# Joining the mixing phase and the expert phase of a two-phase kernel in one block

### Which function is being tuned?

```
x  = x + tanh(g_xattn) * mixing(layernorm(x), ctx, lens)      # 64 batches x 512 tokens x 512
     # mixing: rmsnorm, h @ W_in (512x512) + depooled patches gathered per token
xn = layernorm(x)                                            # all 32768 tokens
top 2 of 8 experts per token; each expert takes its first 1024 tokens (CAPACITY)
for e in range(8):
    a = xin @ W[e];  b = xin @ V[e]                          # 1024x512 @ 512x1024
    y = a * (b * sigmoid(b)) @ W_out[e]                      # 1024x1024 @ 1024x512
    x[tok] += tanh(g_ffn) * prob * y
```

### Which lines change?

Both phases become one block. What expert 0 needs first (token pairs loaded, transposed, split and summed; the first unit's weights summed and split) is put between the tiles of batches 61 to 63, pair by pair, in SBUF that the mixing phase has done with: buffers of both phases are laid out from two sides, and each step waits for the semaphore that gives its room back. The token operand is stored pair by pair, so that a matmul reads it in four pieces of 128. At an expert's start the weights of the lists are made after the units, and in a unit VectorE makes the sum `u2` before it splits the next unit's weight sums. The diff below leaves out changes of indentation, functions that only move, and the layout of single buffers.

```diff
 # layout of the tokens in phase two
-        t_hi = sb("t_hi", [P, 7, QC, HALF], F32R)
-        t_lo = sb("t_lo", [P, 7, QC, HALF], F32R)
+        t_room = sb("t", [P, PAIRS, 2, 7, QC, P], F32R, "right")
+        t_hi, t_lo = t_room[:, :, 0], t_room[:, :, 1]
...
-                                     (t_hi[:, b, c, :], t_lo[:, b, c, :]), fresh and c == 0, c == QC - 1)
+                                 (t_hi[:, :, b, c, :], t_lo[:, :, b, c, :]), fresh and c == 0, c == QC - 1)
 # mix, sync, gathered_batch(b, k)
+                if b == BATCH - 3:
+                    eng.wait_ge(shared.lists_done, 1)
+                    eng.wait_ge(sumsq_ready, BATCH)
+                    eng.wait_ge(patch_ready, BATCH - 1)
+                    prologue.load_first_pair(eng, 0)
+                    prologue.load_first_pair(eng, 1)
+                if b == BATCH - 2:
+                    prologue.load_first_pair(eng, 2)
+                if b == BATCH - 1:
+                    prologue.load_first_pair(eng, 3)
 # mix, gpsimd, quiet_batch(b, k)
+                if b == BATCH - 3:
+                    eng.wait_ge(sumsq_ready, BATCH)
+                    eng.wait_ge(patch_ready, BATCH - 1)
+                    prologue.sum_weights(eng, 0)
+                if b == BATCH - 2:
+                    prologue.lo_token_sums(eng, 0)
+                if b == BATCH - 1:
+                    prologue.lo_token_sums(eng, 1)
+                    prologue.lo_token_sums(eng, 2)
+                    prologue.sum_weights(eng, 1)
 # mix, tensor, quiet_batch(b, k), after the products of tile t
+                    if (b, t) == (BATCH - 3, 3):
...
+                        prologue.turn_pair(eng, 0, 0)
+                    if (b, t) == (BATCH - 2, 2):
+                        prologue.turn_pair(eng, 0, 1)
+                    if (b, t) == (BATCH - 1, 0):
+                        prologue.turn_pair(eng, 0, 2)
+                    if (b, t) == (BATCH - 1, 1):
+                        eng.wait_ge(gated_ready, BATCH - FIRST_GATHERED)
+                        prologue.turn_pair(eng, 0, 3)
 # mix, scalar, quiet_batch(b, k), after norm_tile of tile t
+                    if (b, t) == (BATCH - 2, 0):
+                        prologue.hi_tokens(eng, 0, 0)
+                    if (b, t) == (BATCH - 2, 3):
+                        prologue.hi_tokens(eng, 0, 1)
+                        prologue.hi_token_sums(eng, 0, 0)
+                    if (b, t) == (BATCH - 1, 1):
+                        prologue.hi_token_sums(eng, 0, 1)
+                        prologue.hi_tokens(eng, 0, 2)
+                    if (b, t) == (BATCH - 1, 2):
+                        prologue.hi_tokens(eng, 0, 3)
+                        prologue.hi_weights(eng, 0)
+                    if (b, t) == (BATCH - 1, 3):
+                        prologue.hi_token_sums(eng, 0, 2)
+                        prologue.hi_token_sums(eng, 0, 3)
 # mix, vector, quiet_batch(b, k), after lo_tile of tile t
+                    if (b, t) == (BATCH - 2, 1):
+                        prologue.lo_tokens(eng, 0, 0)
+                    if (b, t) == (BATCH - 2, 2):
+                        prologue.sum_tokens(eng, 0, 0)
+                    if (b, t) == (BATCH - 1, 0):
+                        prologue.sum_tokens(eng, 0, 1)
+                    if (b, t) == (BATCH - 1, 1):
+                        prologue.lo_tokens(eng, 0, 2)
+                    if (b, t) == (BATCH - 1, 2):
+                        prologue.sum_tokens(eng, 0, 2)
+                        prologue.lo_tokens(eng, 0, 3)
+                    if (b, t) == (BATCH - 1, 3):
+                        prologue.sum_tokens(eng, 0, 3)
+                        prologue.lo_weights(eng, 0)
...
                     add_tile(n, b // GROUP, k, t)
                     if b > FIRST_GATHERED:
                         add_gathered(b - 1, (k - 1) % GROUP, t)
+                    if (b, t) == (BATCH - 2, 3):
+                        prologue.lo_tokens(eng, 0, 1)
                 if end:
+                    prologue.lo_token_sums(eng, 3)
                     for t in range(TPB):
                         add_gathered(b, k, t)
+                    hold(eng, summed, TPB * (BATCH - FIRST_GATHERED), shared.over)
 # experts, new waits (those for the room of the pairs)
+        def hi_tokens(eng, e, p):
...
+                if p == 1:
+                    eng.wait_ge(shared.patch_ready, BATCH)
+                    eng.wait_ge(shared.x1_ready, TPB * (BATCH - 2))
+                if p == 2:
+                    eng.wait_ge(shared.x1_ready, TPB * (BATCH - 1))
+                if p == 3:
+                    eng.wait_ge(shared.x1_stored[0], DMA * (BATCH // GROUP))
+                if p >= 2:
+                    eng.wait_ge(t_sum_lo_ready, p - 1)
...
+        def hi_weights(eng, unit):
+
+            eng.wait_ge(shared.x1_stored[1], DMA * (BATCH // GROUP))
+            hi_weight_sums(eng, unit, V_UNIT)
+            hi_weight_blocks(eng, unit, 1, 0, V_UNIT)
 # experts, sync
-                for p in range(PAIRS):
-                    for t in (p, p + PAIRS):
-                        eng.dma_start(h[:, t, 0:D], tok_rows[0][:, t, 0:D]).then_inc(first_tok_loaded[p], DMA)
+            eng.wait_ge(shared.over, 1)
+            eng.wait_ge(turned, PAIRS)
             load_quarter(eng, io, wv_raw[1], 0, 1, wv_loaded[1])
             eng.dma_start(list_expert[:], io["c_list_expert"]).then_inc(const_loaded, DMA)
             for e in range(EXPERTS):
                 eng.dma_start(lists[:, e].rearrange("p (t w) -> p t w", w=META), meta[e]).then_inc(const_loaded, DMA)
 # experts, scalar, split_out(e, chunk)
                 eng.wait_ge(o_loaded, DMA * (HC * e + chunk + 1))
                 if chunk == 0:
                     wait_count(eng, lowered, ET * e)
+                if not later(e):
+                    eng.wait_ge(shared.over, 1)
                 eng.activation(o_hi[:, chunk, :], o_raw[:], ACT.Copy).then_inc(o_hi_ready, 1)
 # experts, vector, body(e, last), one unit
-                            if not ends:
-                                split_sums(unit + 1, 1 - m)
...
                         combine(unit, m, "u2", u2, 1, p1, "p6", None)
                         if not ends:
-                                split_first(unit + 1, next_q, 1 - m)
+                            lo_weight_sums(eng, unit + 1, 1 - m)
                         combine(unit, m, "u4", into["c22"], 2, u2, "p5", "u2")
+                        if q == QUARTERS - 1 and m == W_UNIT:
+                            split_h(e, 0, 0)
                         if not ends:
-                                split_last(unit + 1, next_q, 1 - m)
+                            lo_weight_first(eng, unit + 1, next_q, 1 - m)
+                            lo_weight_last(eng, unit + 1, next_q, 1 - m)
                         combine(unit, m, "c22", into["c22"], 3, into["c22"], "p7", "u4")
...
+                if later(e):
+                    hold(eng, new_ready, ET * e, passed)
+                else:
+                    weigh_lists()
```

More of the change, by code:

```diff
@@ L329, in judged, with turns @@
             return not isinstance(g, int) or g >= ROUTED - 1
[L331 removed]
+        def turns(eng, turn, quiet_batch, after, closing):
             for g in range(ROUTED):
@@ new lines, in sync @@
+                with eng.Fori(ROUTED, LAST) as g:
+                    turn(g)
+                load_first_quarter()
+                turn(LAST, last=True)
+                eng.wait_ge(shared.lists_done, 1)
+                eng.wait_ge(shared.over, 3)
+                for p in range(ET // 2):
+                    prologue.load_first_pair(eng, p)
+            with eng.Else():
+                for i in range(1, GROUP):
+                    eng.wait_ge(plug_loaded[i], DMA * (ROUTED + 1))
+                for b in range(GROUP * ROUTED, BATCH):
+                    if b == GROUP * LAST:
+                        load_first_quarter()
+                    gathered_batch(b, b % GROUP)
@@ new lines, in turn, with quiet_batch @@
+                            depool(b + 1, k + 1)
+                        mix_tile(n, b, k, t, lambda: route_step(b, k, t) if routing else None)
+                if routing and judged(g):
+                    hold(eng, flag_ready, g - ROUTED + 2, passed)
+            def quiet_batch(b, k):
+                for t in range(TPB):
+                    n = TPB * b + t
+                    end = b == BATCH - 1
+                    if not (end and t == TPB - 1):
+                        turn_tile(n + 1, (t + 1) % 2)
+                    if t == TPB - 1 and not end:
+                        depool(b + 1, k + 1, quiet=True)
+                    if b < FIRST_GATHERED:
+                        mix_tile(n, b, k, t, lambda: None)
+                    else:
+                        project(n, t, lambda: None, last=True)
+                    if (b, t) == (BATCH - 3, 3):
+                        eng.wait_ge(r_copied, TPB * (GROUP * ROUTED - 2) - 1)
```

(299 more changed lines are left out.)

1923 lines of the change are left out of this document (849 added, 1074 removed).

### Where does the old version spend its time?

How to read it: one execution, slowest core, us unless ns; L and a number is a source line. 1 busy time by engine, 2 the same in 40 slices (tenths; PEclk the granted TensorE clock), 3 DMA queues, 4 the chain that set the end, 5 groups by cost and what they waited for, 6 DMA issues and landing times. The chain is left out here.

```text
span 2063.0 us, 31312 instructions
## 1 busy us (share of the span) xinstructions
PE 1991.7 (97%) x9703; PEld 1633.7 (79%) x9703; DVE 1567.5 (76%) x3224; ACT 954.0 (46%) x1609; POOL 979.1 (47%) x903
## 2 busy tenths in 40 slices
PE   5999999999999999999779999999999999999998
PEld 3888888788888888888668878788888887888776
DVE  7788888788888888888678587776777767677673
ACT  3556565555555555555344334343443434343341
POOL 2145455555555555555364453545535345353532
PEclk9999999999999999999989999999999999999999
DMA  5456653688888888888632323223222332232311
GB/s 150 146 181 232 218 177 109 195 270 271 275 268 265 268 268 276 269 269 278 213 81 82 125 85 108 97 81 127 99 94 86 102 112 97 97 113 77 107 45 67
DMA packets 177200, 334.17 MB, mean 162 GB/s; under 512 B 26480, under 2 KB 61300, under 8 KB 177079
## 3 DMA queue, kind: packets, MB, share of 16 engines
q1 hardware_dynamic: 140428, 231.03, 34.8%
q0 software_dynamic: 33600, 99.92, 14.8%
q10 hardware_dynamic: 3051, 1.73, 0.3%
HBM read 224.20 MB, written 119.05 MB: 166 GB/s over the span
## 5 line engine op out<-in xcount | busy, mean ns | idle before, releaser
L593 PE MATMUL ps_o<-w_hi,xt_hi 128*128 128x512 f32 x1024 | 422.5, 413 | 0.0
L595 PE MATMUL ps_o<-w_hi,xt_lo 128*128 128x512 f32 x1024 | 402.9, 393 | 0.0
L594 PE MATMUL ps_o<-w_lo,xt_hi 128*128 128x512 f32 x1024 | 400.1, 391 | 0.0
L1424 PE MATMUL bank<-t_hi,a_hi 128*128 128x512 f32 x896 | 355.4, 397 | 23.9 <-DVE t_lo L1675 11.7
L1425 PE MATMUL bank<-t_lo,a_hi 128*128 128x512 f32 x896 | 350.4, 391 | 0.0
L1426 PE MATMUL bank<-t_hi,a_lo 128*128 128x512 f32 x896 | 350.2, 391 | 0.0
L731 ACT ACTIVATE xt_hi<-ps_t 128x512 fp32r<-128x512 f32 x256 | 151.9, 593 | 358.2 <-PE ps_t L567 358.2
L894 DVE SCALAR_TENSOR_TENSOR x<-ps_o,gate,x_in 128x512 f32<-128x512 f32 x256 | 191.8, 749 | 116.8 <-PE ps_o L595 87.7
L526 POOL DMA_INDIRECT rows<-pool_dram,plug_rows x188 | 205.0, 1090 | 56.2 <-issue 51.2
L1424 PEld LDWEIGHTS bank<-t_hi,a_hi 128*128 128x128 f32 x896 | 168.9, 188 | 76.4 <-DVE raised L1633 21.3
L595 PEld LDWEIGHTS ps_o<-w_hi,xt_lo 128*128 128x128 f32 x1024 | 192.1, 188 | 43.5
(11 more groups left out here) (171 smaller groups left out, 3690.7 us busy)
## 6 DMA issues: line engine op xcount, KB each, us to landing
x_in<-in_x SPq DMA_DIRECT2D x64, 1024.0 KB
out_x<-x SPq DMA_DIRECT2D x63, 1024.0 KB, 5.2
c_in<-in_ctx SPq DMA_DIRECT2D x64, 308.0 KB
o_raw<-in_W_out SPq DMA_DIRECT2D x64, 256.0 KB, 3.0
tok<-tokens_dram SPq DMA_DIRECT2D x56, 256.0 KB, 2.8
weights<-in_W SPq DMA_DIRECT2D x16, 512.0 KB, 3.5
weights<-in_V SPq DMA_DIRECT2D x16, 512.0 KB, 4.6
wv_raw<-in_W SPq DMA_DIRECT2D x16, 512.0 KB, 3.6
```

The costliest lines, as they stand in the source:

```text
L593: eng.matmul(ps_o[j][:], xt_hi[j][:, own], w_hi[:, c, :], start=c == 0, stop=False)
L594: eng.matmul(ps_o[j][:], xt_hi[j][:, own], w_lo[:, c, :], start=False, stop=False)
L595: mm = eng.matmul(ps_o[j][:], xt_lo[j][:, own], w_hi[:, c, :], start=False, stop=last and c == KC - 1)
L1424: eng.matmul(out, s_hi, m_hi, start=first, stop=False, skip_group_check=True)
```

### How long did it take before?

| what | us |
|---|---|
| median of 3 runs | 2064.3 (2063.93 to 2064.41) |
| profiled execution | 2064.81 |
| its span in the profile | 2063.0 |
| PE busy (share of the span) | 1991.7 (97%) |
| DVE busy | 1567.5 (76%) |
| ACT busy | 954.0 (46%) |
| POOL busy | 979.1 (47%) |

### What was expected?

TensorE was taken to set the end where the change acts. Of 34 us lost between the phases 23 stay, gaining 11; 6 from the units' sums make 17 us, so 2047 us, between 2036 and 2058.

### What happened to the run time?

Run time stayed within half a per cent, up by 0.38%.

| kernel | median us | ratio to the kernel before, 95% interval |
|---|---|---|
| before | 2064.49 | |
| changed | 2071.89 | 1.0038 (1.0028 to 1.0047) |

The change costs 7.4 us. The profiled execution of the changed kernel took 2077.02 us, 5 us above its median: its batches already ran 3.4 us late before batch 61, after low clock in the first 50 us and once at 367 us.

What follows compares the result with a forecast made beforehand.

Steps and rivals of the forecast that it cites:

- the seam: Between the mixing phase and the first expert: about 34 us lost before, 23 us estimated to remain, 11 us gained.
- The strongest way to a slower kernel: Token operand in four pieces: 0.015 us more on each of 2,688 matmuls would cost 40 us, ending at 2087 us.
- 23 us of old and new losses against 34: Between the phases: 23 us put back, against 34 us from the 28.4 us gap, 2.4 of waiting, some 3 of clock.
- The first large gap: Last mixing to first expert matmul, 28.4 us: 4 us put back until VectorE has the last pair and weights.
- the waits and transposes in batches 62 and 63: End of mixing: 3 us for 32 transposes among the matmuls, 2 us of waits from VectorE's added work.
- VectorE's last low sums: Start of the first expert: 1.5 us put back for these sums.
- the first unit's second sum: First expert's first unit: 2.5 us put back again for its sums.
- ScalarE's wait for the first row of W_out: Second unit: row requested behind eight list issues (9.34 us), ScalarE waits ahead of its gates, TensorE waits an estimated 8 us.
- the clock: Between the phases: some 3 us lost before at granted clock 0.89 between 1045 and 1060; 2 us put back.
- The order of the sums: In the units: making the first sum earlier should recover about 6 of TensorE's 8.2 us waiting for VectorE's raised sums.

Runs made afterwards that it cites:

- the three paddings: The changed kernel with paddings of 64 bytes on the left, 32 on the right and 64 ahead of the hidden rows: 2069.93 us (ratio 1.0022).

### Why was the prediction wrong?

The forecast was 2047 us, 17 us faster; the kernel took 2071.9, 7.4 us slower. Three steps lead from the one time to the other, each the difference of two measured kernels. With the new order of VectorE's sums alone, the old kernel gained 1.6 us (2063.1). The joined block with the operands of the expert products at their old distance from each other took 2061.4 us, 1.7 less than that: the gain at the seam, where the same two traces show it (153.3 and 151.6 us from the start of batch 61 to the end of the first expert's input products). The layout that the change really has lost 10.5 us. Each time is known to about 2 us, so the first two steps are not clear of noise by themselves; the third is.

**The main cause was not in the forecast: its sum put a change of the matmuls' pace at nothing, and gave no reason.** It took the pace as given and asked only where TensorE waits. A matmul has a stationary operand, loaded as weights, and a moving one. Laying out both phases from two sides of SBUF moved the two against each other: in the output product the stationary one came to start 64 bytes past the moving one, modulo 512 bytes of a partition, and in the W units (the products with W) 416 bytes past it, where both distances had been zero. A matmul then followed the last after 233.4 instead of about 227 ns, and an output product took 47.5 instead of 46.4 us, eight times. With only small paddings and two small tiles moved, so that these distances were zero again, the changed kernel took 2061.4 us: 10.5 us less. The output products bring 9.7 us of that (47.5 to 46.3 us in each of eight experts); the input products only 0.2 us an expert, since at the faster step the W units wait for VectorE instead. The reverse was shown too: two paddings of 64 bytes alone made the old kernel 10 us slower, 2075.0 us.

**The strongest way to a slower kernel was named with the wrong mechanism.** The forecast feared that a token operand read in four pieces would make matmuls slower, by 15 ns each. The V units (the products with V) read the same four pieces at distance zero and stayed at 228 ns; the output product, which reads one piece, slowed by 6.

**The seam: right mechanism, terms too small.** The forecast put 23 us of old and new losses against 34 and counted on 11. The first large gap did shrink, from 28.4 to 6.15 us (4 forecast). But the waits and transposes in batches 62 and 63 cost 9.8 us (5 forecast), 4.1 of it waits (2 forecast): TensorE stood 3.0 us for VectorE's sums of the second token pair, at the point where the third pair was to be transposed. VectorE's last low sums held TensorE 0.65 us (1.5 forecast), and of the 2.5 us forecast for the first unit's second sum nothing was seen. ScalarE's wait for the first row of W_out, forecast to hold TensorE for 8 us, held it 9.67; with that row requested ahead of the lists the kernel took 2066.0 us, 5.9 less, and the wait was 1.89 us. And the clock was put back at 2 us: TensorE ran at the lower of its levels, 1.2 instead of 2.4 GHz (granted clock 0.50), from 1031.5 to 1039.7 us, after 6.15 us of standing, and from 1061.2 to 1067.0, after 9.67. That is some 17 and 14 matmuls at 0.43 instead of 0.23 us, 6.3 us. Together 9.8 + 6.15 + 0.65 + 9.67 + 6.3 = 32.6 us against 34 in this one execution. The clock's part differs between executions: with the three paddings, 7 instead of 14 matmuls behind the second of these waits ran at the lower level. Of the 34, the 3 us for the clock were read too narrowly: 0.89 between 1045 and 1060 us makes 1.7, and eight more slow matmuls, ahead of 1045, bring it to 3.5.

**The order of the sums: 6 us forecast, 1.6 measured, within its uncertainty of none.** With the new order alone the old kernel took 2063.1 us. The forecast took 6 of the 8.2 us of waits for the raised sums as removable by starting the first sum earlier. That wait did shrink in each W unit, but the work taken from its front went between the second and third sum, where 3.3 us of splits hold the seventh product for 0.7 us in the last W unit of an expert, and a new wait of 0.5 us came in its second V unit. So an expert's input products took 80.3 us where they had taken 80.1; only those of the last expert got shorter, 77.6 instead of 80.7 us.

What stays open: the placement and the late row were repaired apart, and together only while the output product was still slow (2063.7 us); the two full repairs were not run together.

### What carries over to other kernels?

When a change moves buffers, compare the pace of the untouched matmuls before looking for waits: a busy engine hides a slower step (TensorE was busy 97% of the span before and after), and 6 ns on each of the 1,536 matmuls of the output products, some 9 us, outweighed what the order of the sums and the seam had won. Work that is moved into a full pipeline has to be priced by the in-order engine that must finish it next, and loads that the next phase needs first belong at the head of their queue. A wait that is moved within one engine's order need not be removed; look at which sum the slack came from.

### What did the runs show of the hardware that was not expected?

The step of 512-column matmuls, each with its own weight load, depends on where its two operands start relative to each other: 226.7 to 229.2 ns at distance 0 modulo 512 bytes, 228.9 at 448 (64 bytes the other way), and 232.5 to 233.5 at 64, 128 and 416. The start as such did not set it: distance 0 was fast with both operands at 192 and with both at 448. Other distances, and whether 256 would already do as the period, were not tried; the mixing phase, broken up by transposes, shows no clear effect (229.9 ns at distance 0, 229.2 and 230.1 at 448). Why the chip does this no run shows. The Trainium skill, page "TensorE: Matmul & The Clock Gate", section "Back-to-back issue gap", says that in a stream of weight loads and matmuls the spacing is set by both. The runs fit that in so far as the step goes with the place of the stationary operand against the moving one (227.2 ns at distance 0, 233.4 at 64); no run separates the two. Its figure of about 131 ns for such a stream at 512 columns is not seen here: the fastest settled step is 226.7 ns.
